# Graph attention with an adjacency weight: batches written out, adj loads issued ahead of the store, the last pass split two and two, and two more weight tiles a chunk on VectorE

### What does this kernel compute?

```python
q, k, v = (split_heads(x @ W.T) for W in (Wq, Wk, Wv))
scores = jnp.einsum('bhqd,bhkd->bhqk', q, k) / math.sqrt(HEAD_DIM)
scores = scores + jnp.log(adjacency + 1e-06)[:, None, :, :]
attn = jax.nn.softmax(scores, axis=-1)
out = jnp.einsum('bhqk,bhkd->bhqd', attn, v)
x = layernorm(x + out @ Wo.T + bo)
```

### Which lines change?

All eight batches are written out, so no engine loops over them. `on_vector` gains the batch: tiles 2 and 3 are VectorE's also in block 26 of each 32 (`RELIEF_AT`, an even block, three blocks behind the scaling of sums in the second pass), and in every block from block 110 of the last batch on (`BOTH_FROM`). The counts that engines wait for are computed by the new `vector_tiles` and `scalar_tiles`. SyncE issues the adj loads of a chunk's last step ahead of the store, and the load of the residual into `y` moves from behind that store to block 6 of the next chunk's first pass.

```diff
+RELIEF_AT = 2 * NW + 10
+BOTH_FROM = (NPASS - 2) * 2 * NW + 14
...
-def on_vector(i, x):
-    return i % 2 == 1 and x >= 2
+def on_vector(b, i, x):
+    relief = i % (2 * HG * NW) == RELIEF_AT or b == B - 1 and i >= BOTH_FROM
+    return x >= 2 and (i % 2 == 1 or relief)
+
+def vector_tiles(b, i):
+    return (NBLK + 2 * NC) * b + sum(2 for k in range(i) if on_vector(b, k, 2))
+
+def scalar_tiles(b, i):
+    return 4 * (NBLK * b + i) - vector_tiles(b, i)
...
-        def attention_batches(engine, body):
-            body(0, True, False)
-            with engine.Fori(1, B - 1) as b:
-                body(b, False, False)
-            body(B - 1, False, True)
+        def attention_batches(body):
+            for b in range(B):
+                body(b, b == 0, b == B - 1)
...
+            def load_residual(C):
+                sp.wait_ge(out_done, LEAD + 16 * C)
+                sp.dma_start(y[:, :, :].rearrange("p t d -> p (t d)"), xb_rows[bass.ds(C * P, P), :]).then_inc(xres_in, 16)
...
-                        if g == 1 and u == 15:
-                            if not (first and c == 0):
-                                store(b, c - 1)
-                            sp.wait_ge(out_done, LEAD + 16 * (NC * b + c))
-                            sp.dma_start(y[:, :, :].rearrange("p t d -> p (t d)"), xb_rows[bass.ds((NC * b + c) * P, P), :]
-                                         ).then_inc(xres_in, 16)
+                        if g == 0 and u == 6 and before:
+                            load_residual(NC * b + c - 1)
                         if step % 4 == 3:
...
                                 load_adj(NC * b + cc, k)
+                        if g == 1 and u == 15 and not (first and c == 0):
+                            store(b, c - 1)
...
-                    a, x = (i + LB + 1, 2) if i % 2 == 0 else (i + LB, 3)
-                    if not (last and a >= NBLK):
-                        weights_a(b, a, x, ps[:, banks[("s", a, x)], :])
+                    for item in block_items(i, first, last):
+                        if item[0] == "s" and on_vector(b, item[1], item[2]):
+                            weights_a(b, item[1], item[2], ps[:, banks[item], :])
...
-                if i % 2 == 0:
-                    pool.wait_ge(exp_b, 6 * half + 4)
+                if not on_vector(b, i, 2):
+                    pool.wait_ge(exp_b, scalar_tiles(b, i) + 4)
...
-                    pool.wait_ge(exp_b, 6 * half + 6)
+                    pool.wait_ge(exp_b, scalar_tiles(b, i) + 2)
```

More of the change, by code:

```diff
@@ L71, in block_of @@
     return j, s, w
-def on_vector(i, x):
-    return i % 2 == 1 and x >= 2
+def on_vector(b, i, x):
[5 more added lines that the diff above has]
+    return 4 * (NBLK * b + i) - vector_tiles(b, i)
 def exp_place(i, x):
-    return 6 - x if i % 2 else x + 1
+    return 2 - x if i % 2 else x + 1
 def max_unit(j, u, last):
@@ L327, in consumed @@
                 i, x = k, item[2]
[L328 to L331, removed]
+                if on_vector(b, i, x):
+                    return mul_a, LEAD + vector_tiles(b, i) + x - 1
+                return exp_b, scalar_tiles(b, i) + exp_place(i, x)
             return y_done, LEAD + (NC * b + k) * QT + item[2] + 1
@@ L537, in attend_batch @@
                             rden_load(b, j, 0)
-            attention_batches(sp, attend_batch)
+            attention_batches(attend_batch)
             raw_out(B - 1, NPASS - 1, 1)
@@ L542, in _ @@
             rden_load(B - 1, NPASS - 1, 1)
+            load_residual(NC * B - 1)
             store(B - 1, NC - 1)
@@ L642, in score @@
                                           qst[:, j % 2, h, :], start=True, stop=True)
-                mm.then_inc(st_a if on_vector(i, x) else st_b, 1)
+                mm.then_inc(st_a if on_vector(b, i, x) else st_b, 1)
             def ring_item(item, bank, b):
@@ L692, in attend_batch @@
                                     pe.wait_ge(mul_b, LEAD + V + 1)
-                                if x == 2 and i % 2 == 1:
-                                    pe.wait_ge(mul_a, LEAD + NBLK * b + i + 1)
+                                if x == 2 and on_vector(b, i, x):
+                                    pe.wait_ge(mul_a, LEAD + vector_tiles(b, i) + 2)
                                 h = x % 2
@@ L704, in attend_batch @@
                         ring_run(item, held, banks, b)
-            attention_batches(pe, attend_batch)
+            attention_batches(attend_batch)
         @block.scalar
@@ L742, in exponent @@
                 i, x = item[1], item[2]
-                half = NBLK // 2 * b + i // 2
-                if on_vector(i, x):
-                    act.wait_ge(st_a, 2 * half + x - 1)
+                if on_vector(b, i, x):
+                    act.wait_ge(st_a, vector_tiles(b, i) + x - 1)
                     nc.scalar.activation(bank, bank, ACT.Exp, scale=SCALE).then_inc(exp_a, 1)
@@ L749, in exponent @@
                         act.wait_ge(pv_done, NBLK * b + i + 1)
-                    act.wait_ge(st_b, 6 * half + exp_place(i, x))
+                    act.wait_ge(st_b, scalar_tiles(b, i) + exp_place(i, x))
                     nc.scalar.activation(pw[:, i % RB, x, :], bank, ACT.Exp, scale=SCALE).then_inc(exp_b, 1)
@@ L802, in attend_batch @@
                         normalize(b, NC - 1, t)
-            attention_batches(act, attend_batch)
+            attention_batches(attend_batch)
         @block.vector
@@ L831, in weights_a @@
                 dve.wait_ge(pv_done, NBLK * b + i + 1)
-                dve.wait_ge(exp_a, NBLK * b + i + x - 2)
+                dve.wait_ge(exp_a, vector_tiles(b, i) + x - 1)
                 nc.vector.tensor_tensor(pw[:, i % RB, x, :], bank, adjT[:, c % 2, 2 * w + 1, :], ALU.mult
@@ L839, in turn_adj @@
                 if kt == 0 and cc > 0:
-                    dve.wait_ge(mul_a, LEAD + NBLK * b + 2 * HG * NW * (cc - 1))
+                    dve.wait_ge(mul_a, LEAD + vector_tiles(b, 2 * HG * NW * (cc - 1)))
                     dve.wait_ge(mul_b, LEAD + NBLK * b + 2 * HG * NW * (cc - 1))
@@ L924, in _ @@
             for item in prologue_ring_items():
-                if on_vector(item[1], item[2]):
+                if on_vector(0, item[1], item[2]):
                     weights_a(0, item[1], item[2], ps[:, prologue_ring()[item], :])
@@ L966, in attend_batch @@
                         aggregate(b, *item[1:])
-            attention_batches(dve, attend_batch)
+            attention_batches(attend_batch)
         @block.gpsimd
@@ L1052, in attend_batch @@
                     norm_scalars(b, NC - 1)
-            attention_batches(pool, attend_batch)
+            attention_batches(attend_batch)
 _INS = ["x", "adj", "L0_gnn_Wq", "L0_gnn_Wk", "L0_gnn_Wv", "L0_gnn_Wo", "L0_gnn_bo"]
```

### What did one profiled run look like?

How to read it: one execution, slowest core, us unless ns; L and a number is a source line. 1 busy time by engine, 2 the same in 40 slices (tenths; PEclk the granted TensorE clock), 3 DMA queues, 4 the chain that set the end, 5 groups by cost and what they waited for, 6 DMA issues and landing times.

```text
span 4126.1 us, 95631 instructions
## 1 busy us (share of the span) xinstructions
PE 4007.0 (97%) x31504; PEld 1313.3 (32%) x31504; DVE 3629.3 (88%) x3619; ACT 2611.0 (63%) x4805; POOL 3709.7 (90%) x1259
## 2 busy tenths in 40 slices
PE   9999999999999999999999999999999999999997
PEld 5553222323332333223332333323222233322232
DVE  5678999999998999989998999989998899999992
ACT  3335666666666666666666666656666666666664
POOL 3127999999998999989998999989999999999997
PEclk9999999999999999999999999999999999999999
DMA  7996333543344333443345333543345433553320
GB/s 269 279 291 160 62 68 80 115 76 61 70 109 94 70 71 80 98 83 71 70 87 113 71 68 68 104 91 70 65 82 114 75 61 70 112 99 66 69 47 25
DMA packets 1434852, 395.48 MB, mean 96 GB/s; under 512 B 1281616, under 2 KB 1397456, under 8 KB 1434320
## 3 DMA queue, kind: packets, MB, share of 16 engines
q1 hardware_dynamic: 1434320, 388.87, 43.2%
HBM read 286.39 MB, written 84.41 MB: 90 GB/s over the span
## 4 chain that ended last, share of the span: by engine, by line
POOL 44%; PE 31%; issue 21%; SPq 1%; DMA 1%; DVE 1%; ACT 1%; POOLq 0%; ACTq 0%; DVEq 0%
POOL pw L998 25%; POOL pw L1002 16%; PE ps L696 13%; PE ps L641 7%; PE ps L595 6%; PE ps L579 4%; POOL attnT L1011 2%; POOL rstd L1031 1%; DMA adjT<-in_x 1%; PE ps L570 1%; PE ps L656 1%; SPq L386 1%; ACT pw L751 1%; DVE mpart L852 0%; SPq L354 0%
## 5 line engine op out<-in xcount | busy, mean ns | idle before, releaser
L852 DVE TENSOR_REDUCE mpart<-ps 128x4 f32<-128x2048 f32 x1024 | 2341.6, 2287 | 249.1 <-PE ps L595 222.2
L751 ACT ACTIVATE pw<-ps 128x512 f32<-128x512 f32 x3072 | 1665.6, 595 | 1239.9 <-PE ps L641 1239.8
L998 POOL TENSOR_TENSOR pw<-pw,adjT 128x2048 f32<-128x2048 f32 x512 | 2330.1, 4551 | 125.6 <-ACT pw L751 124.4
L696 PE MATMUL ps<-pw,vmain 128*33 128x512 f32 x8192 | 1946.5, 596 | 36.2 <-POOL pw L998 32.6
L1002 POOL TENSOR_TENSOR pw<-pw,adjT 128x1024 f32<-128x1024 f32 x512 | 1218.4, 2380 | 20.7 <-ACT pw L751 20.7
L641 PE MATMUL ps<-qst,kmain 98*64 98x512 f16 x8192 | 1182.2, 388 | 36.9 <-ACT pw L751 19.9
L595 PE MATMUL ps<-knat,qnat 32*128 32x512 f16 x12288 | 851.1, 379 | 2.0 <-DVE mpart L852 1.5
L833 DVE TENSOR_TENSOR pw<-ps,adjT 128x512 f32<-128x512 f32 x1024 | 681.1, 665 | 72.6 <-ACT ps L746 72.6
L696 PEld LDWEIGHTS ps<-pw,vmain 128*33 128x33 f32 x8192 | 463.4, 111 | 864.4 <-issue 664.5
L641 PEld LDWEIGHTS ps<-qst,kmain 98*64 98x64 f16 x8192 | 377.3, 109 | 992.4 <-issue 674.6
L746 ACT ACTIVATE ps<-ps 128x512 f32<-128x512 f32 x1024 | 621.0, 606 | 0.6 <-PE ps L641 0.6
(11 more groups left out here) (39 smaller groups left out, 804.8 us busy)
## 6 DMA issues: line engine op xcount, KB each, us to landing
adj_nat<-in_adj SPq DMA_DIRECT2D x2048, 64.0 KB, 2.3
qk_parts<-adjT SPq DMA_DIRECT2D x64, 512.0 KB, 4.4
qst<-qk_parts SPq DMA_DIRECT2D x192, 128.0 KB, 2.7
kmain<-qk_parts SPq DMA_DIRECT2D x192, 128.0 KB, 3.1
adjT<-in_x SPq DMA_DIRECT2D x32, 512.0 KB, 7.0
v_rows<-pw SPq DMA_DIRECT2D x32, 512.0 KB, 5.5
xb_rows<-pw SPq DMA_DIRECT2D x32, 512.0 KB, 6.2
knat<-qk_parts SPq DMA_DIRECT2D x32, 512.0 KB, 4.4
```

Of the source, the lines that this page charges most:

```text
L696: mm = nc.tensor.matmul(pvd[h * 64:h * 64 + VW, :], vmain[:, g, 2 * w + x // 2, 2 * s + h, :], pw[:, i % RB, x, :], start=(w == 0 and x < ...
L751: nc.scalar.activation(pw[:, i % RB, x, :], bank, ACT.Exp, scale=SCALE).then_inc(exp_b, 1)
L852: nc.vector.tensor_reduce(mpart[:, k % 2, :, t, kc], banks, AX_X, ALU.max).then_inc(max_red, 1)
L998: nc.gpsimd.tensor_tensor(both, both, adjT[:, c % 2, 2 * w:2 * w + 2, :].unsqueeze(2) .to_broadcast([P, 2, 2, QC]), ALU.mult).then_inc(mul ...
```

### How fast was the old version?

| | |
|---|---|
| time, median of 3 runs | 4121.33 us (4119.46 to 4128.03) |
| profiled execution, its own time | 4127.91 us |
| its span | 4126.1 us |
| PE (TensorE) busy | 4007.0 us, 97% |
| POOL (GpSimd) busy | 3709.7 us, 90% |
| DVE (VectorE) busy | 3629.3 us, 88% |
| ACT (ScalarE) busy | 2611.0 us, 63% |
| VectorE weight tile 128x512 (L833), mean | 665 ns, x1024 |
| VectorE maxima 128x2048 (L852), mean | 2287 ns, x1024 |
| ScalarE exp of a tile (L751), mean | 595 ns, x3072 |
| ScalarE idle before the adj step (L729), for the DMA | 36.4 us in 11 waits |

### What was expected?

Mid-batch, TensorE (6.92 us per two blocks) and GpSimd (6.81 us) were taken to stand close together. 4121 - 25 (seams) - 16 (last pass) - 5 (relief) = 4075 us, between 4045 and 4103.

### What happened to the run time?

| | before | after |
|---|---|---|
| time, median of 4 runs | 4123.63 us | 4064.82 us |
| lowest to highest | 4119.46 to 4128.03 us | 4064.4 to 4067.1 us |
| span of the profiled execution | 4126.1 us | 4063.3 us |

The account below looks back on a forecast made before the run.

Parts of the forecast that it names:

- the seams: Where the loop is entered, repeats or left: 4.1 us lost at each of 7; writing out batches gains 25 us.
- The last pass: No maxima, GpSimd sets 6.81 us a pair; split two and two, about 5.0 us over nine pairs, 16 us gained.
- the relief: Once a chunk, 2.2 us off GpSimd and 1.33 us onto VectorE: 0.15 us a chunk, 5 us gained in all.
- the loads' order: SyncE's order of loads gives nothing: no ScalarE wait for adj falls in the seam that was read.
- A chunk inside a batch: Of 115.9 us TensorE needs 114.4; some 1.5 us is waiting for GpSimd, behind its scaling and norm steps.

### Why the forecast of a faster kernel held, and which of its steps did not

**The main cause.** The kernel became 58.8 us faster, and the seams between batches account for it: the seven chunks that hold one took 870.3 us and take 811.3 us. The last pass gives 8.6 us, the two further VectorE tiles a chunk (the relief) nothing, the 22 other chunks lost 1.6 us, and 3.2 us are lost up to the first norm. These are differences of two spans and add up to 62.8 us; they are 4 us more than the 58.8 us of the medians, because the profiled execution of the kernel before was 4.3 us above its median. Two causes overlap in the seams. Where the loop repeats, TensorE stood idle for 2.0 to 3.3 us with no semaphore to wait for and then, at the three repeats read, ran for some 6 us at a mean granted clock of about 0.72. And SyncE, late by its own jump back to the start of the loop, by the store and by the loads behind it, issued the adj load of the new batch after ScalarE needed it. Two of TensorE's stops in the kernel before:

```profile
1272.59 0.90 PE L641 MATMUL ps<-qst,kmain 98*64 98x512 f16 x4 [3.31 <-issue]
...
1745.72 0.62 PE L641 MATMUL ps<-qst,kmain 98*64 98x512 f16 x4 [2.02 <-issue]
```

SyncE's queue in the kernel before, at the start of batch 3, and the step that waited:

```profile
1741.55 0.42 SPq L397 DMA_DIRECT2D out<-y  x1
1746.16 0.37 SPq L520 DMA_DIRECT2D y<-xb_rows  x1
1746.78 4.75 SPq L386 DMA_DIRECT2D adj_nat<-in_adj  x8
1754.75 1.35 SPq L462 DMA_DIRECT2D rin<-pvd_s  x2
...
1760.35 9.05 SPq L354 DMA_DIRECT2D kmain<-qk_parts  x12
1769.73 4.33 SPq L386 DMA_DIRECT2D adj_nat<-in_adj  x8
```

```profile
1776.15 1.06 ACT L729 ACTIVATE adj_nat<-adj_nat 128x1024 f32<-128x1024 f32 x1 [4.59 <-DMA adj_nat<-in_adj]
```

One adj load goes out 5.2 us behind the store, the next queue entry 3.2 us behind the end of that load's issues, the twelve loads of `kmain` take 9.05 us, and the load that ScalarE needs goes out only at 1769.73. With the batches written out and nothing else changed these three were 3.3, 0.1 and 7.63 us. Writing out alone made the kernel 46.2 us faster and took the excess of the seams from 59.2 to 7.7 us, the new order of loads alone gave 21.8 us. Written out on SyncE alone it gave 20.1 us, on all engines but SyncE only 8.6 us, because there ScalarE's wait for adj rose from 36.4 to 49.2 us in all. The sum of the parts isn't the whole: the engines race SyncE to the adj load, and who is relieved of the jump decides whether the load is late.

**Seams, forecast 25 us with the loads' order worth nothing: the right place, the wrong mechanism, less than half the size.** The forecast took 10.99 us instead of 6.92 between two groups of matmuls near 830 us for the loop's jump, and counted seven of those. The row that ScalarE's timeline of the kernel before has for that moment says otherwise:

```profile
829.22 1.06 ACT L729 ACTIVATE adj_nat<-adj_nat 128x1024 f32<-128x1024 f32 x1 [3.98 <-DMA adj_nat<-in_adj]
```

The 4.1 us were a late adj load. The loop is entered some 28 us earlier: at the repeats TensorE's stop began 32.9 us behind the norm, and here that place is 801 us. TensorE's groups stand there 3.2 and 3.7 us apart in turn, as inside a batch, at a granted clock of 1.00. So entering costs TensorE no jump, and the sentence that no wait for adj falls in the seam was drawn from the wrong moment. Such waits stand in all seven seams (3.9 to 5.3 us each), and the true jump, at five repeats, comes on top. Seven alike seams of 4.1 us gave 29 us; the distances of the norms give 59.2 us. The page of before had the hint, 36.4 us of ScalarE waiting for adj, and its counterpart in the order of issues was dismissed.

**A chunk inside a batch, forecast: TensorE waits some 1.5 us for GpSimd.** Right in kind, too large. With two of GpSimd's tiles a chunk multiplied by nobody, the chunk went from 115.87 to 115.00 us, so the wait is worth 0.87 us. The forecast's 114.4 us for TensorE alone came from a pair time and an estimate for the projections; the chunk without the wait took 0.6 us more.

**The relief, forecast 5 us: none.** The direction of the reasoning (VectorE's tiles take back what GpSimd gives) was right, and the exchange is complete: TensorE's one wait of 0.8 us for GpSimd becomes three score tiles that follow at 0.6 us instead of 0.2 us, because VectorE's weight tiles hold their banks. VectorE had 7.6 us idle in a chunk, 0.48 us a pair of blocks and not the forecast's 0.3. Without the relief the kernel took 4061.03 us, with it 4064.82 us; each measured beside the kernel before, the ratios are 0.9854 (0.9838 to 0.9871) and 0.9858 (0.9841 to 0.9875).

**The last pass, forecast 16 us: 8.6 us.** The forecast set the new pace at 5.0 us a pair by the busiest engine, ScalarE. The chain of waits in the kernel after shows the pace and what makes it:

```profile
4012.94 1.72 PE ps L709 x8
4014.66 0.76 PE ps L654 x6
4015.42 1.72 PE ps L709 x8
4017.14 0.24 PE ps L654 x2
...
4017.46 1.09 ACT pw L763 x2
...
4018.60 0.41 PE ps L654 x2
4019.01 1.72 PE ps L709 x8
```

A pair takes 4019.01 - 4012.94 = 6.07 us and runs through two engines in turn: TensorE's scores wait for ScalarE to empty one of the three score banks, and its weighted sums stand in the same queue. And four of the nine pairs also hold the projection of the chunk before and took 7.10 us in both kernels (from 4036.45 to 4043.55 before, from 3985.41 to 3992.51 after), so those became no shorter. The term was mis-sized because the pace was taken from one engine's busy time and not from the chain.

**The sum.** The forecast gave 46 us in 25 + 16 + 5; the trace gives 62.8 us between the two spans as 59.0 + 8.6 - 1.6 - 3.2. That the time came out only 10 us off is in part luck: a last pass and a relief taken too large made up for a part of the seams taken too small. Most of the loss of 3.2 us is in the stage that projects, whose code is the same in both: TensorE's first scores behind a stop of 1.44 us start at 335.88 us before and at 338.43 us after. The first norm stood at 536.0 us with the batches written out alone and also with the whole change less its relief, at 539.95 us with the whole change, and between 535.3 and 540.0 us in all eight kernels. What moves it stays open.

**The clock.** In the kernel before with SyncE alone written out, the clock was 1.00 ahead of the jump, TensorE was idle 3.52 us, and the 8 us behind ran at 0.57 on average, close to the lower of the two levels (1.2 of 2.4 GHz). So this stop was paid nearly twice. In the kernel before, a stop of 2.02 us had a clock of 1.00 ahead of it and 0.81, 0.50 and 0.83 in the three stretches of 2 us behind it. The Trainium skill (TensorE: Matmul & The Clock Gate, What's actually happening) says that the throttled state is the default and that activity releases it. The trace agrees: the low clock stands behind the stop, and it was 1.00 again after TensorE had worked on (from 1276 us on).

**The jump.** TensorE's idle time that ended with no semaphore was 14.2 us in 6 pieces before and 1.4 us in one piece after (that one lies ahead of the loop, in both kernels). The Trainium skill (Runtime: NRT & Kernel Launch, Instruction fetch mechanics) says that a taken branch to code outside the window at hand makes the engine fetch it before it can go on. The traces agree in kind: only the five repeats show the idle time, entry and exit don't. The instruction queues moved more in the kernel with the loop:

```profile
span 4126.1 us, 95631 instructions
...
q8 instruction: 275, 4.51, 0.5%
q14 instruction: 257, 2.11, 0.2%
```

Most of their fall, from 6.62 to 5.16 MB, is 95631 instructions becoming 80656. But the bytes for one instruction fell too, from 69.2 to 64.0. At 64.0 a piece (an estimate from these counts) the kernel before fetched 0.50 MB more than it executed, the one with SyncE alone written out 0.41 MB, the one with the loop left on SyncE alone 0.08 MB, the one with all batches written out nothing. This fits code being fetched again at the repeats. That the fetch itself fills TensorE's 2.0 to 3.3 us wasn't isolated.

### What carries over to other kernels?

Lay one instruction that comes once an iteration over the whole trace and take its distances first: they say in one table where a change can earn anything, and that seams of 10 us hide behind engines that are busy for 97% of the span. Before a gap is given to a cause, read what every engine did at that very moment; a gap near a loop's end may belong to a load that was issued late. Where two waits end on the same race, test each engine's part alone, since the savings don't add; and work moved from a waited-for engine to another helps only if its results don't hold the banks that the next work needs.

### What did the runs show that was not expected?

- A loop's repeat stopped TensorE for 1.7 to 3.5 us (fifteen repeats in three kernels). It cost 4.8 to 7.2 us in all in the kernel with SyncE alone written out, where ScalarE waited at most 1.3 us for adj at a repeat. Entering and leaving the loop cost 0.7 us and nothing with the new order of issues.
- Freeing the four engines other than SyncE of the jump gave 8.6 us, freeing SyncE alone 20.1 us, freeing all five 46.2 us.
- At the start of batch 3, twelve register-addressed DMA issues took 9.05 us on SyncE's queue, the same twelve with fixed addresses 7.63 us; over the batches 1 to 6 it was 8.6 to 9.8 us in the loop and 7.6 to 8.8 us written out.
